# GPS layer on one core: Out sums at four per three slots, one-pass bias products, and a last half group of 245 nodes

### What does this kernel compute?

```python
xn = layernorm(x)
h = batchnorm(xn) * gamma + beta
feat_in, feat_out = h @ W_in + b_in, h @ W_out + b_out
a_in  = segment_sum(feat_in[src]  * iw[:, None], dst, num_segments=N)    # "In"
a_out = segment_sum(feat_out[dst] * ow[:, None], src, num_segments=N)    # "Out"
xi = concatenate((a_in, a_out), 1) @ W_x2i + b_x2i
hh = h @ W_h2h
...                                   # two gates mix h; attention adds its rows
x = x + gnn + mix
y = layernorm(x)                      # the last stage, "FFN"
all_out = experts(y)                  # 4 experts: 256-128-64-256, relu, biases eb1, eb2, eb3
shared  = shared_mlp(y)               # 256-256-128-256, biases sb1, sb2, sb3
w = top-2 weights of softmax(y @ gW + gb)
out = x + shared + sum_e w[e] * all_out[e]
```

### Which lines change?

Three things. `slot_plan` gives 4 Out entries to 3 slots instead of 6 to 5. The products of the last layer's biases (K = 5 in fp32: four expert weights and a one, by eb3 and sb3) become f32r products with K = 20: weights and biases are stacked four times, the weights as rounded part, rounded part, rest, rest, and the biases as top, rest, top, rest. Their preparation is new work: eight bias loads in place of two, one mark column on GpSimd, two VectorE instructions once and two in each group. The last half group takes 245 columns instead of 320 in the gate, shared and expert products of layers 1 and 2.

```diff
+NBIAS = NEXP + 1
+LAST_HALF = N - (NG - 1) * GN - HN
 def slot_plan():
     for s in range(ENT):
-        upto = min(ENT, (6 * s + 9) // 5)
+        upto = min(ENT, (4 * s + 6) // 3)
...
-        B3 = DEN[:, 4608:4864]
+        B3 = DEN[0:4 * NBIAS, 4608:4864]
+        B3_TOP = DENR[0:4 * NBIAS, 4864:5120]
+        B20 = WPSR[0:4 * NBIAS, 0:C]
-        WGT = R4F[:, GN:2 * GN]
+        WGT = R4R[0:4 * NBIAS, GN:2 * GN]
+        W20J = W20[:, :].rearrange("p (j s e) -> p j s e", j=GB, s=4)
...    sync: weights of the last stage
-                             (W2s, sW2.rearrange("(k p) n -> p k n", p=P)), (W3s, sW3), (B3[0:NEXP, :], eb3),
-                             (B3[NEXP:NEXP + 1, :], sb3.rearrange("(a n) -> a n", a=1)),
+                             (W2s, sW2.rearrange("(k p) n -> p k n", p=P)), (W3s, sW3),
+                             *((B3[s * NBIAS:s * NBIAS + NEXP, :], eb3) for s in range(4)),
+                             *((B3[s * NBIAS + NEXP:(s + 1) * NBIAS, :], sb3.rearrange("(a n) -> a n", a=1)) for s in range(4)),
...    gpsimd, early: low_rows is -1 on the rows of the rest, 0 elsewhere
+            ch.link(gp, gp.memset(low_rows, 0.0))
+            for n, mark in ((1, -1.0), (2, 0.0), (3, -1.0)):
+                last = gp.affine_select(out=low_rows, in_=low_rows, compare_op=ALU.is_gt, fill=mark, base=n * NBIAS,
+                                        pattern=[[0, 1]], channel_multiplier=-1)
...    scalar
-                    act.activation(WGT[0:NEXP + 1, lo:hi], ps[0:NEXP + 1, 0:hi - lo], ACT.Copy).then_inc(free[b], 1)
+                    act.activation(WGT[:, lo:hi], ps[0:4 * NBIAS, 0:hi - lo], ACT.Copy).then_inc(free[b], 1)
...    tensor
-            pe.wait_ge(s_w3, 16 * 7)
+            pe.wait_ge(s_w3, 16 * 13)
+            def width(g, h):
+                return LAST_HALF if (g, h) == (NG - 1, 1) else HN
...    gates, s1, e1, s2 and e2 take width(g, h) columns in place of HN, as here
-                    product(HN, [(WC[0][:, k, m * P:(m + 1) * P], AIN[:, k, seg]) for k in range(KC)])
+                    w = width(g, h)
+                    product(w, [(WC[0][:, k, m * P:(m + 1) * P], AIN[:, k, seg.start:seg.start + w]) for k in range(KC)])
...
-                        last = pe.transpose(ps[0:NEXP + 1, n * P:(n + 1) * P], t_w5[:, j, :], ident[:, :])
+                        last = pe.transpose(ps[0:4 * NBIAS, n * P:(n + 1) * P],
+                                            W20[:, j * 4 * NBIAS:(j + 1) * 4 * NBIAS].bitcast(f32), ident[:, :])
+                if g == 0:
+                    pe.wait_ge(s_b20, 1)
...
-                    mm(ps[:, 0:C], WGT[0:NEXP + 1, n], B3[0:NEXP + 1, :], start=False, stop=True).then_inc(full[b], 1)
+                    mm(ps[:, 0:C], WGT[:, n], B20, start=False, stop=True).then_inc(full[b], 1)
...    vector, between the slots and the FFN
+            dve.wait_ge(s_w3, 16 * 13)
+            dve.wait_ge(s_low, 1)
+            link(v.tensor_copy(B3_TOP, B3))
+            v.scalar_tensor_tensor(B20, B3_TOP.bitcast(f32), low_rows[0:4 * NBIAS, :], B3, ALU.mult, ALU.add).then_inc(s_b20, 1)
...    vector, in each group
                 link(v.tensor_tensor(t_w5[:, :, 0:NEXP], t_o1, t_o2, ALU.add))
+                w5 = t_w5.unsqueeze(2).to_broadcast([P, GB, 2, NBIAS])
+                link(v.tensor_copy(W20J[:, :, 0:2, :], w5))
+                v.tensor_tensor(W20J[:, :, 2:4, :], w5, W20J[:, :, 0:2, :].bitcast(f32), ALU.subtract)
```

More of the change, by code:

```diff
@@ L136, in gps_layer @@
               sb3, eW1, eb1, eW2, eb2, eW3, eb3, gW, gb, out):
-    f32, i32, bf16 = mybir.dt.float32, mybir.dt.int32, mybir.dt.bfloat16
+    f32, i32, bf16, f32r = mybir.dt.float32, mybir.dt.int32, mybir.dt.bfloat16, mybir.dt.float32r
     ALU, ACT, AX = mybir.AluOpType, mybir.ActivationFunctionType, mybir.AxisListType
@@ L163, in gps_layer @@
         RING = sb("rings", [P, 8208])
+        dense_at = -(-nc.sbuf_base // 32) * 32
         DEN = sb("dense", [P, 5120])
+        DENR = nc.alloc_sbuf_tensor_at("rounded_dense", [P, 5120], f32r, offset=dense_at)
         XLT = sb("x_again", [P, GB * C])
+        wps_at = -(-nc.sbuf_base // 32) * 32
         Wps = sb("Wproj", [P, KC * C])
+        WPSR = nc.alloc_sbuf_tensor_at("rounded_biases", [P, KC * C], f32r, offset=wps_at)
+        planes_at = -(-nc.sbuf_base // 32) * 32
         R4 = sb("edge_planes", [P, 4, EC])
+        R4R = nc.alloc_sbuf_tensor_at("rounded_planes", [P, 4 * EC], f32r, offset=planes_at)
+        W20 = sb("weight_parts", [P, GB * 4 * NBIAS], f32r)
         SRCI = sb("source_rows", [P, EC], i32)
@@ L308, in gps_layer @@
         upto_f = few(1)
+        low_rows = few(1)
         REL = few(4 * QC).rearrange("p (s j) -> p s j", s=4)
@@ L407, in gps_layer @@
         s_ramp = sem("ramp_in_psum")
+        s_low = sem("lower_rows_marked")
+        s_b20 = sem("bias_parts_ready")
         s_hp = sem("h_parts_staged")
@@ L660, in _ @@
             gp.sem_inc(s_scl, 4)
+            ch.link(gp, gp.memset(low_rows, 0.0))
+            for n, mark in ((1, -1.0), (2, 0.0), (3, -1.0)):
+                last = gp.affine_select(out=low_rows, in_=low_rows, compare_op=ALU.is_gt, fill=mark, base=n * NBIAS,
+                                        pattern=[[0, 1]], channel_multiplier=-1)
+                if n < 3:
+                    ch.link(gp, last)
+            last.then_inc(s_low, 1)
             gp.wait_ge(s_flag, 1)
@@ L1348, in _ @@
                 last.then_inc(full[b], 1)
-                s1_done = [product(HN, [(W1s[:, k, (q // 2) * P:(q // 2 + 1) * P], XT1[:, k, (q % 2) * HN:(q % 2 + 1) * HN])
-                                        for k in range(KC)]) for q in range(4)]
-                e1_done = [product(HN, [(W1e[:, k, q // 2, :], XT1[:, k, (q % 2) * HN:(q % 2 + 1) * HN]) for k in range(KC)])
+                parts = [slice(h * HN, h * HN + width(g, h)) for h in range(2)]
+                s1_done = [product(width(g, q % 2), [(W1s[:, k, (q // 2) * P:(q // 2 + 1) * P], XT1[:, k, parts[q % 2]])
+                                                     for k in range(KC)]) for q in range(4)]
+                e1_done = [product(width(g, q % 2), [(W1e[:, k, q // 2, :], XT1[:, k, parts[q % 2]]) for k in range(KC)])
                            for q in range(8)]
                 taken(s1_done)
-                s2_done = [product(HN, [(W2s[:, k, :], S1[:, k, h * HN:(h + 1) * HN]) for k in range(2)]) for h in range(2)]
+                s2_done = [product(width(g, h), [(W2s[:, k, :], S1[:, k, parts[h]]) for k in range(2)]) for h in range(2)]
                 taken(e1_done)
@@ L1360, in _ @@
                     for e in range(2):
-                        last = mm(ps[e * EH2:(e + 1) * EH2, 0:HN], W2e[:, 2 * m + e, :],
-                                  E1[:, 2 * m + e, h * HN:(h + 1) * HN], start=True, stop=True)
+                        last = mm(ps[e * EH2:(e + 1) * EH2, 0:width(g, h)], W2e[:, 2 * m + e, :],
+                                  E1[:, 2 * m + e, parts[h]], start=True, stop=True)
                     last.then_inc(full[b], 1)
```

### Where does the old version spend its time?

The page is one execution under the profiler, slowest core; times in us unless marked ns, Lnnn a source line. Parts: engine busy times, 40 slices in busy tenths (PEclk is TensorE's granted clock), DMA queues, the critical chain, the costliest instruction groups (busy, mean ns, idle before and its releaser), DMA issues.

```text
span 1385.2 us, 28011 instructions
## 1 busy us (share of the span) xinstructions
PE 1207.7 (87%) x7147; PEld 993.7 (72%) x7147; DVE 646.8 (47%) x1472; ACT 560.7 (40%) x1468; POOL 820.0 (59%) x870
## 2 busy tenths in 40 slices
PE   2478878778888999978789899999999999999977
PEld 1356556566666777768789899999998766666655
DVE  5993335631343232365454455555554444444522
ACT  6343432432223343354444455555554433224312
POOL 4677777777777777777777677777777401101100
PEclk9997989989999999989999999999999998999989
DMA  5576657877988888567787788788884310100100
GB/s 149 172 219 193 219 192 233 255 258 244 313 305 249 265 271 284 195 222 238 243 259 229 224 263 258 234 270 262 260 270 127 111 39 19 39 20 20 39 20 17
DMA packets 121795, 266.52 MB, mean 192 GB/s; under 512 B 22562, under 2 KB 47016, under 8 KB 121640
## 3 DMA queue, kind: packets, MB, share of 16 engines
q1 hardware_dynamic: 82696, 160.40, 38.3%
q0 software_dynamic: 37632, 103.01, 21.9%
q10 hardware_dynamic: 1312, 1.31, 0.3%
HBM read 199.64 MB, written 65.01 MB: 191 GB/s over the span
## 4 chain that ended last, share of the span: by engine, by line
PE 50%; POOL 14%; issue 13%; DMA 11%; DVE 5%; ACT 2%; ACTq 2%; POOLq 2%; SPq 1%; DVEq 1%
PE low_banks L1300 10%; PE low_banks L1273 10%; PE bank L1049 9%; PE low_banks L1309 8%; POOL rows_by_source L732 8%; DMA XROW<-xn_rows,source_rows 6%; POOL XROW L744 6%; PE low_banks L1049 5%; DMA rows_by_source<-rings,places_by_source 3%; POOLq L718 2%; PE bank L1228 1%; ACT rings L939 1%; ACTq L442 1%; DMA rings<-edges_by_target 1%; DVE AGG_in L1453 1%
## 5 line engine op out<-in xcount | busy, mean ns | idle before, releaser
L732 POOL DMA_INDIRECT rows_by_source<-rings,places_by_source x392 | 401.5, 1024 | 133.2 <-issue 112.1
L744 POOL DMA_INDIRECT XROW<-xn_rows,source_rows x392 | 370.5, 945 | 149.1 <-issue 102.7
L1273 PE MATMUL low_banks<-XROW,rings 128*128 x984 | 270.0, 422 | 59.9 <-ACT rings L914 34.6
L939 ACT ACTIVATE rings<-XROW,small 128x256 f32 x492 | 209.7, 496 | 241.1 <-POOLq L748 127.0
L1300 PE MATMUL low_banks<-rings 128*128 128x128 f32 x1968 | 247.4, 280 | 35.9 <-ACT rings L939 27.5
L1300 PEld LDWEIGHTS low_banks<-rings 128*128 128x128 f32 x1968 | 236.5, 196 | 43.5 <-issue 31.1
L912 ACT ACTIVATE rings<-low_banks x123 | 125.6, 1021 | 348.4 <-PE low_banks L1273 254.1
L1273 PEld LDWEIGHTS low_banks<-XROW,rings 128*128 128x128 f32 x984 | 193.8, 207 | 90.1 <-issue 64.1
L1309 PE MATMUL low_banks<-rings 128*128 128x128 f32 x1968 | 238.7, 277 | 0.0
L1309 PEld LDWEIGHTS low_banks<-rings 128*128 128x128 f32 x1968 | 230.5, 194 | 0.0
L1551 DVE SCALAR_TENSOR_TENSOR rings<-rings,target_no 128x512 f32<-128x512 f32 x123 | 92.2, 750 | 186.9 <-PE low_banks L1273 177.5
(11 more groups left out here) (330 smaller groups left out, 1340.1 us busy)
## 6 DMA issues: line engine op xcount, KB each, us to landing
rings<-rows_by_source SPq DMA_DIRECT2D x123, 514.0 KB
rings<-edges_by_target SPq DMA_DIRECT2D x123, 512.0 KB, 5.3
rows_by_source<-rings,places_by_source POOLq DMA_INDIRECT x392
XROW<-xn_rows,source_rows POOLq DMA_INDIRECT x392
xn_rows<-XROW SPq DMA_DIRECT2D x5, 640.0 KB, 7.2
x_plus_mix_rows<-AGG_in SPq DMA_DIRECT2D x5, 640.0 KB, 9.2
h_parts_of_gates<-x_again SPq DMA_DIRECT2D x5, 640.0 KB, 6.3
x_again<-h_parts_of_gates SPq DMA_DIRECT2D x5, 640.0 KB
```

The costliest lines, as they stand in the source:

```text
L732: gp.indirect_dma_start(row_dram[:, :], On(ap=ADDR[:, k:k + 1], axis=0), GST[q % 4][:, j, :], None).then_inc(s_sc[q % 4], 16)
L744: gp.indirect_dma_start(GATH[q % 4][:, j, :], None, xn_dram[:, :], On(ap=SRCI[:, k:k + 1], axis=0)).then_inc(s_ga[q % 4], 16)
L939: last = act.activation(GW_ROWS[i % 2][:, j, :], GATHF[:, ds(at, C)], ACT.Copy, scale=RELW[:, i % 4, j:j + 1])
L1273: last = mm(low[:, ds((slot + (j * C + 1)).with_bounds(min_val=j * C + 1, max_val=1025 + j * C), C - 1)], OHT[i % 2][:, j * P:(j + 1) * P] ...
```

### What were the times without the change?

| | |
|---|---|
| time, median of 3 runs | 1380.93 us (1373.78 to 1381.11) |
| profiled execution: its own time; its span | 1386.93 us; 1385.2 us |
| busy, share of the span | PE 87%, PEld 72%, DVE 47%, ACT 40%, POOL 59% |
| 601 to 1129 us | L1300, In matmuls: 1968 records, 123 slots; L1309, Out matmuls: 1968 records |
| gathers of that stage, L744 | 392, from 581.8 to 1100.2 us, 946 ns each |
| idle of POOL before the gathers | issue 102.7 us, DMA of a gather before 27.1 us, ACT L939 19.3 us |
| PE idle before L1300 | ACT rings L939 27.5 us (18 times), DVE rings L1785 8.1 us (once) |
| 1129 to 1385 us | the FFN groups |

### What happened to the run time?

The edit saved 1.4% of the run time.

The changed kernel takes 1357.09 us (median of 4 runs, 1356.02 to 1362.87) against 1377.36 us for the kernel before on the same chip: ratio 0.9864, 95% interval 0.9814 to 0.9914, so 1.4% faster; the medians lie 20.3 us apart. The profiled execution took 1357.78 us, its span is 1356.0 us. The profiled execution of the kernel before took 1386.93 us, 9.6 us over its median, so differences between these two profiles come out larger than the change.

The account below looks back on a forecast made before the run. Early slots wait for gathered rows, later ones are bound by TensorE. Slots give 10 + 3 - 1 = 12 us, the tail 8 + 2.5 - 1 = 9.5 us: 21.5 us off 1380.9 makes 1359 us, range 1349 to 1371.

Parts of the forecast that it names:

- 5.6 Out sums go into idle time, 10 us: In the 42 slots up to 800 us, the new slot plan puts 5.6 Out sums of 1.79 us into TensorE's idle time: 10 us.
- ten fewer slots with two gate products, 3 us: Gate products spread over 31 slots instead of 21; about ten fewer two-product slots, 4.26 us where matmuls need 3.96, give 3 us.
- 1 us goes back to waits for gathers in the thin slots: Slots no longer holding two gate products then wait for gathers, which takes 1 us back from the slots' gain.
- a bias product as one pass, 8 us: Behind the slots, a one-pass bias product saves about 0.33 us on each of 25 tiles: 8 us.
- the narrower last half shows 2.5 us: In the last half group, 75 of 320 columns saved on 26 matmuls make 3.3 us, of which 2.5 us show.
- new VectorE work returns 1 us: The added VectorE work at the border and in each group costs 1 us of the gain.
- the sum of 9.5 us: Gain forecast behind the slots: 8 us for biases and 2.5 us for the narrower last half, less 1 us for VectorE work.
- The strongest other way: Denser Out row loads slow every gather by some 5%, 25 us over the stage, eating both gains: 1385 us; slower given 0.03.

### Why was the prediction right?

The kernel became 20.3 us faster, 1377.4 to 1357.1 us; the prediction said 1359 us, 21.5 us less. It took 12 us from the 123 slots in which In and Out sums are made and 9.5 us from the work behind them. Measured alone, the new slot plan made the kernel 12.9 us faster and the other two changes 12.0 us. The total and both parts agree with the forecast within their intervals; of the smaller terms below, two of 1 us did not appear and one came out smaller.

**The main cause: Out sums moved into time in which TensorE waited for gathered In rows.** In the first 198.6 us of the stage the kernel before made 42 In sums and 50 Out sums, the changed kernel 42 and 56. The new slot plan alone made the kernel 12.9 us faster (8.3 to 17.3) and its slots 15.5 us shorter, 528.1 to 512.6 us. When half of the gathers were left out, TensorE's 27.5 us of waiting for scaled In rows went to nothing, and the same plan then shortened the slots by only 3.4 us and the kernel by 5.0 us. So most of the plan's gain, some 8 us by the times of the runs and 12 us by one profile each, is there only when TensorE waits for gathers.

Two executions with the old plan differ by 5 us in the slots (528.1 and 522.9 us), so the share is not known more closely. Half of the gathers are also half of their traffic: which part of the gather stream sets its pace is open. The early slots pay because a gather is started each 1.32 us (518.4 us for 392), early and late, and early slots need more of them: 164 gathers started by 800 us, when 42 slots were done, and 228 more served the other 81 slots, 3.9 against 2.8 a slot (rows of the kernel before, up to 800 us and from there):

```profile
L744 POOL DMA_INDIRECT XROW<-xn_rows,source_rows x164: 940/946/992, 581.8 to 798.9; - x164
L744 POOL DMA_INDIRECT XROW<-xn_rows,source_rows x228: 941/946/962, 800.1 to 1100.2; - x114
```

From 680 to 720 us a slot took 4.9 us; TensorE, which needs 3.94 us, has time left there for more Out sums.

**The step "5.6 Out sums go into idle time, 10 us" held.** Six more Out sums, 10.7 us at 1.79 us each, went into the same time. The waits for scaled rows went from 27.5 us (23.8 us in a second execution with the old plan) to 17.6 us in the changed kernel and to 19.8 us with the plan alone. The step counted TensorE's waiting only. What it left out is that the matmuls around the waits were longer too: for the same 102 slots TensorE was busy 415.5 us with the waits and 403.5 us without them. So leaving out half of the gathers made the slots 39.5 us shorter, not 27.5 us (by the medians of the runs the kernel became 35.6 us faster).

About 6.8 us of the 12 us are the clock (an estimate from its three slices of 40 us with a granted clock of 0.96, 0.91 and 0.96); the others show at full clock too, around the waits, where the profile models the ends of matmuls. In the changed kernel two such slices, both at 0.96, lose 3.2 us, so some 3.6 us of its shorter slots are clock. The plan's 15.5 us in the slots, beyond 10 us for waits and 3.4 us for gate products, are within what the clock and the scatter of 5 us can give. The Trainium skill, "TensorE: Matmul & The Clock Gate", section "What's actually happening", says that activity releases a clock that is throttled by default. The trace agrees in that each of the three slices of the kernel before below 1.00 holds a wait of 2 to 3.3 us; but idle time alone does not set it, as from 640 to 680 us TensorE idled 8.8 us in shorter pieces, the longest 2.2 us, at 1.00.

**The step "ten fewer slots with two gate products, 3 us" held**: 3.4 us where the gathers were out of the way, from one profile with each plan. In such a slot the second product waits for a bank that VectorE frees only after the slot's own In sum; a slot of 4.26 us with two becomes one of 2.86 us with one.

**The step "1 us goes back to waits for gathers in the thin slots" did not show.** In the changed kernel the slots with one product follow each other at 2.86 us without a wait. The kernel buffers four groups of rows, and after 800 us of the kernel before a slot needed 2.8 gathers on average, which may be why.

**The step "a bias product as one pass, 8 us" held.** A tile's three last products, two of experts and that of the biases, take 1.37 us instead of 1.68 us, 0.31 us on each of 25 tiles, 7.8 us. Of the 0.31 us that are left for the bias product, one pass of 256 columns would be 0.11 us (an estimate: a quarter of the 0.43 us that a plain one takes). The rest goes with a gap: the weight load of the bias product comes after 0.33 us of idle time in both kernels. The Trainium skill, "FP8 and Floating Point Precision", section "TensorE Precision Notes", gives true fp32 four passes through the array; four times 256 columns at 2.4 GHz are 0.43 us (an estimate from that page), and the trace has 0.43 us. The Trainium skill, "TensorEngine Tiling (Array Packing)", section "Key Properties", says that a change of tiling mode drains the engine. If 5 or 20 rows among products of 128 rows are such a change, the gap of 0.33 us fits it; this is not shown, as no run here varied the rows by themselves.

**The step "the narrower last half shows 2.5 us" came out smaller, as far as the profiles tell.** In the last group a run of 16 PE records in that layer takes 3.81 us instead of 4.31 us, and 11 products take 10.35 us instead of 11.84 us. But the first 12 records of that layer took 6.07 us in the changed kernel and 5.15 us before, 0.9 us back, although a third of them are narrowed. These rows (length, PE, PEld, DVE, ACT, POOL busy, clock, DMA share, GB/s) are that stretch of the changed kernel and then of the kernel before:

```profile
1319.50:1325.50 6.00, 6.00 (x13) 4.14 (x14) 0.54 (x3) 1.05 (x2) 0.00 (x0) 0.51 0.01 1
```

```profile
1346.20:1351.30 5.10, 5.10 (x13) 3.43 (x14) 0.53 (x3) 1.05 (x2) 0.00 (x0) 0.65 0.01 2
```

Both follow a wait of 7.0 us for VectorE and begin at the 1.2 GHz level (0.50); the clock rose later in the changed kernel. This was no single case: from the first of these records to the first one behind them, the four executions with the old code behind the slots took 4.98 to 5.12 us, the two with the new code 6.04 and 5.49 us. Why the clock rose later with the new code is open.

**The step "new VectorE work returns 1 us" was wrong.** The two instructions at the border (0.28 and 0.47 us) and the two in each group run while TensorE is busy with gate or expert products; its longest waits for VectorE behind the slots are 7.0 and 4.1 us in both kernels. The term should have been near zero.

Behind the slots the sum of 9.5 us was near: with the old slot plan and the other two changes the kernel became 12.0 us faster (7.3 to 16.6). In the profiles, the part behind is 255.7, 252.3, 253.2 and 253.4 us with the old code, and 246.0 and 243.8 us with the new: a mean of 253.7 against 244.9 us, 8.8 us. The rows add up to more (7.8 us for biases and 3.3 us for 26 matmuls narrowed by 75 of 320 columns). In the last group 0.9 and 0.4 us of that went to the later rise of the clock, and where the rest went is not settled. That the sum fits so closely is in part luck: the narrow half came out under its term, and the 1 us for new VectorE work, which did not appear, works the other way.

**The strongest other way**, denser loads of Out rows that slow every gather by 5%, did not happen: 392 gathers took 518.4 us before and 518.6 us after (513.1 and 520.4 us in two further executions, with the old and the new plan), at a DMA share that went from 0.77 to 0.79 in the early slots.

### What carries over to other kernels?

When two streams of work share an engine and one of them is paced by a slow source, look at the pace by window and not on average: what the other stream did in the slow stretch cost no time here (56 sums instead of 50 in 198.6 us), and each sum left for later cost 1.79 us. A test with the slow source thinned out tells how much of a reordering is filled waiting time and how much is something else: here the plan was worth 12.9 us with all gathers and 5.0 us with half of them. And a small product between products of another shape kept a gap when it was made cheaper: 0.62 us became 0.31 us, of which some 0.2 us lie beyond the estimate for the pass itself.

### What did the runs show of the hardware?

Waits on TensorE cost more than their length: 27.5 us of them came with 12 us more busy time for the same matmuls, of which about 6.8 us are stretches at the 1.2 GHz level after waits of 2 to 3.3 us. And after the same wait of 7.0 us in the last group, the same 12 PE records took 5.15 us in one execution and 6.07 us in another, although one product in three was narrowed in the longer one: when the clock rose decided it.
